# One core: token tiles in pairs, the first inner layer inside the recurrence, first turns between the outer products

**Trace summary.** One profiled execution on the slowest core, in us unless ns is written; L12 is line 12 of the kernel. 1 busy time (PEld: TensorE's weight loads), 2 busy tenths in 40 slices (PEclk: granted clock), 3 DMA queues, 4 the chain that ended last, 5 costly groups with the idle time before them and its releaser, 6 DMA issues.

```text
span 7121.3 us, 121880 instructions
## 1 busy us (share of the span) xinstructions
PE 6833.9 (96%) x47616; PEld 2391.7 (34%) x47616; DVE 6195.5 (87%) x12036; ACT 4750.9 (67%) x5959; POOL 211.5 (3%) x73
## 2 busy tenths in 40 slices
PE   6999999999899999999989999999999999999999
PEld 3222453223322245322342224532233222462223
DVE  7999749998799974999879997499978999659997
ACT  3777636777477763677747775367774777537777
POOL 0000000000000010000000001000000000000000
PEclk9999999999999999999999999999999999999999
DMA  5000012000400001100040000110104000021100
GB/s 160 19 19 1 1 45 63 19 19 13 131 19 19 1 1 56 52 19 19 13 131 19 19 1 1 62 46 19 31 10 122 19 19 1 1 67 41 27 23 13
DMA packets 186390, 242.94 MB, mean 34 GB/s; under 512 B 15552, under 2 KB 164032, under 8 KB 185792
## 3 DMA queue, kind: packets, MB, share of 16 engines
q1 hardware_dynamic: 185792, 234.91, 11.9%
HBM read 124.75 MB, written 109.05 MB: 33 GB/s over the span
## 4 chain that ended last, share of the span: by engine, by line
DVE 66%; PE 29%; ACT 2%; issue 2%; DVEq 0%; ACTq 0%
DVE pmax L1020 61%; PE ps L1517 5%; PE ps L1550 5%; PE ps L1376 4%; PE ps L1730 3%; PE ps L1539 2%; PE ps L1401 2%; PE ps L1606 2%; PE ps L1416 1%; PE ps L1580 1%; PE ps L1458 1%; ACT work L657 1%; PE ps L1367 1%; PE ps L1596 1%; DVE mrow L1012 1%
## 5 line engine op out<-in xcount | busy, mean ns | idle before, releaser
L1020 DVE TENSOR_REDUCE pmax<-ps 128x1 f32<-128x512 f32 x8192 | 5103.3, 684 | 98.7 <-PE ps L1539 53.0
L657 ACT ACTIVATE work<-ps 128x1024 f32<-128x1024 f32 x4096 | 4006.1, 1021 | 1214.0 <-PE ps L1517 1193.7
L1517 PE MATMUL ps<-work,k 64*128 64x512 bf16 (+1 forms) x16384 | 3204.4, 380 | 3.5 <-ACT work L657 2.1
L1539 PE MATMUL ps<-k,work 64*128 64x512 bf16 x8192 | 2782.8, 384 | 78.1 <-DVE pmax L1020 76.1
L1550 PE MATMUL ps<-work 128*32 128x512 f32 x16384 | 2182.6, 605 | 2.4 <-ACT work L657 2.4
L1517 PEld LDWEIGHTS ps<-work,k 64*128 64x128 bf16 (+1 forms) x16384 | 965.2, 94 | 2064.9 <-ACT work L657 1477.9
L1539 PEld LDWEIGHTS ps<-k,work 64*128 64x128 bf16 x8192 | 747.1, 93 | 1307.4 <-DVE pmax L1020 1031.1
L1550 PEld LDWEIGHTS ps<-work 128*32 128x32 f32 x16384 | 322.2, 108 | 496.7 <-issue 458.9
L1376 PE MATMUL ps<-work,wfc 128*128 128x512 f32 x512 | 223.2, 594 | 10.0 <-ACT work L565 10.0
L1730 PE MATMUL ps<-wmlp,work 128*128 128x256 f32 x1024 | 223.0, 379 | 0.0
L1041 DVE RECIPROCAL rden<-ps 128x16 f32<-128x16 f32 x128 | 32.8, 256 | 205.5 <-PE ps L1580 202.5
(11 more groups left out here) (149 smaller groups left out, 3391.2 us busy)
## 6 DMA issues: line engine op xcount, KB each, us to landing
q_lead<-work SPq DMA_DIRECT2D x128, 256.0 KB, 2.8
k<-k_lead SPq DMA_DIRECT2D x48, 512.0 KB, 6.6
work<-q_lead SPq DMA_DIRECT2D x48, 512.0 KB, 11.5
k_lead<-work SPq DMA_DIRECT2D x64, 256.0 KB, 2.8
q_rest<-work SPq DMA_DIRECT2D x64, 256.0 KB, 2.6
k_lead<-stage_words SPq DMA_DIRECT2D x64, 256.0 KB, 3.4
k<-k_rest SPq DMA_DIRECT2D x48, 256.0 KB, 7.7
work<-q_rest SPq DMA_DIRECT2D x48, 256.0 KB, 12.7
```

The source lines that it names most:

```text
L657: act.activation(prob[:, g % 2, 2 * half:2 * half + 2, :], ps[:, E_BANK + 2 * half:E_BANK + 2 * half + 2, :], ACT.Exp)\
L1020: ve.tensor_reduce(pmax[:, at:at + 1], ps[:, bank, :], AX.X, ALU.max).then_inc(max_free, 1)
L1517: return pe.matmul(ps[:, E_BANK + 2 * (h % LOW) + h // LOW, :], k6[rows, at_k:at_k + P], q6[rows, at_q:at_q + CH], start=not rest, stop=bo ...
L1539: pe.matmul(ps[:, bank, :], q6[lead_rows(h), at_q:at_q + P], k6[lead_rows(h), at_k:at_k + CH], start=True, stop=True).then_inc(max_ready, 1)
```

**Starting point.**

- time, median of 3 runs: 7118.49 us (7114.78 to 7124.27)
- the profiled execution: time 7123.09 us, span 7121.3 us
- TensorE (PE) busy: 6833.9 us, 96% of the span
- VectorE (DVE) busy: 6195.5 us, 87%
- ScalarE (ACT) busy: 4750.9 us, 67%
- the maxima, VectorE line 1020: 5103.3 us, 8192 of 684 ns
- chain of waits: VectorE 66% (line 1020: 61%), TensorE 29%, ScalarE 2%

**Computes.**

```python
# x: (4, 2048, 256)
def attn(x):                                    # "mixer" between the two ffn blocks
    normed = rms(x)
    k, v = normed @ Wk.T, normed @ Wv.T
    r = sigmoid(normed @ Wr.T)
    kv = (k * v).transpose(1, 0, 2)
    def step(state, kvt):
        return ew * state + kvt, state + eu * kvt
    _, wkv = scan(step, 0, kv)
    x = x + mixer_scale * (r * wkv @ Wo.T)
    h = leaky_relu(rms(x) @ Wfc.T, 0.5)         # 256 -> 1024, the first inner layer
    return x + mlp_scale * (h * h @ Wmlp.T)     # 1024 -> 256, the second
def ffn(x):                                     # 16 heads of 16, over 2048 tokens
    q, k, v = heads(Wq, bq), heads(Wk, bk), heads(Wv, bv)
    attn = softmax((q / norm(q) + emb) * softplus(temp) @ k.T / 4)
    h = attn @ v                                # back to (tokens, 256)
    gates = softmax(h @ Wr.T + br)              # top 3 of 15 kept, and a shared one
    sw = softmax(h @ Ws.T + bs)
    out = h * sum_of_masked_gates
    return out @ Wp.T + bp
x = x + 0.5 * ffn(layernorm(x))
x = x + attn(layernorm(x))
x = x + 0.5 * ffn(layernorm(x))
```

**Patch.**

- In the last steps of the ring the first 12 tiles are turned, turned back and projected in pairs (`beside_tail`), two tiles in each of the steps 1, 2, 3, 4, 6 and 7, where it was one tile in each of 12 steps. ScalarE copies a pair in one instruction, and the gates, the residual and the norms of chunks 0 to 2 move to earlier places in the streams.
- In the recurrence the first inner layer of chunks 0 and 1 (`up(0)`, `up(1)`) stands between `gather(3)`, `mix(2)`, `mix(3)` in TensorE's stream, and the `relu`, `square` and `hidden` that belong to it stand between the weights and the norms of ScalarE's and VectorE's streams. The hidden values have moved to buffers that are free by then.
- `second_norm`: VectorE keeps the refinement of the factors, and ScalarE writes the rows (`second_rows`).
- `late_turn`: the first two chunks of layer 1's input are turned before `down(2)` and `down(3)`, where chunk 0 was turned at the start of `ffn` and chunk 1 after the first keys.

```diff
@@ -280,9 +282,12 @@
 
         TAIL = NC * U - U - LEAD
         EARLY = (C - 1) * TPC
-        TURNS = EARLY + TPC // 2
-        LAST_Y = (7, 3)
-        assert U + LEAD >= EARLY + 4
+        TURNS = KT // 2
+
+
+        TURN_STEPS = (1, 2, 3, 4, 6, 7)
+        LAST_Y = (7, 1)
+        assert U + LEAD >= TURN_STEPS[-1] + 8 and 2 * len(TURN_STEPS) == EARLY
 
...
@@ -687,66 +694,67 @@
 
                 def between(step):
 
+                    if step == 5:
+                        gates_exp(0)
+                    if step == 8:
+                        gates_exp(1)
+                    if step == 11 and layer == 1:
+                        gates_exp(2)
+
+                def behind(step):
+
+                    t = pair_at(step - 2)
+                    if t is not None:
+                        read_y(t)
+                    back = pair_at(step - 1)
+                    if back is not None:
+                        turned_back(back)
+                    if t is not None:
+                        read_y(t + 1)
                     if layer == 0:
+                        if step == 8:
+                            seam_guess(b, 0)
+                        if step == 9:
+                            rms_guess(b, 0, ms_ready, rms_ready)
                         if step == 12:
-                            gates_exp(1)
-                        if step == 15:
                             seam_guess(b, 1)
-
-                def behind(step):
-
-                    if 0 <= step - 1 < EARLY:
-                        turned_back(step - 1)
-                    if 0 <= step - 2 < EARLY:
-                        read_y(step - 2)
-                    if step == 6:
-                        gates_exp(0)
-                    if layer == 0:
-                        if step == 9:
-                            seam_guess(b, 0)
-                        if step == 10:
-                            rms_guess(b, 0, ms_ready, rms_ready)
+                        if step == 13:
+                            gates_exp(2)
                         if step == 14:
                             transposed(b * C, nt_ps, nt_sb, n1_t, 0, 2)
-                        if step == 16:
                             rms_guess(b, 1, ms_ready, rms_ready)
-                        if step == 18:
-                            gates_exp(2)
+                        if step == 19:
+                            seam_guess(b, 2)
                     else:
                         for c in range(C):
-                            if step == c + 1:
+                            if step == (2, 3, 3, 5)[c]:
                                 ln_guess(b, c, s + 1)
-                        if step == 10:
-                            gates_exp(1)
-                        if step == 15:
-                            gates_exp(2)
 
                 for g in range(NC * U):
                     exp_half(g, 0)
                     if g >= TAIL:
                         between(g - TAIL)
                     exp_half(g, 1)
+                    if g >= TAIL:
+                        behind(g - TAIL)
                     if g % U == 0 and g >= U:
                         copy_out(g // U - 1)
-                    if g >= TAIL:
-                        behind(g - TAIL)
                 copy_out(NC - 1)
                 if layer == 0:
                     gather_k(b, 0, 0)
+                    rms_guess(b, 2, ms_ready, rms_ready)
                 turned_back(EARLY)
                 if layer == 0:
-                    seam_guess(b, 2)
+                    gather_k(b, 0, 1)
                 read_y(EARLY)
+                turned_back(EARLY + 2)
                 read_y(EARLY + 1)
-                turned_back(EARLY + 2)
-                if layer == 0:
-                    rms_guess(b, 2, ms_ready, rms_ready)
-                    transposed(b * C + 1, nt_ps, nt_sb, n1_t, 1)
+                if layer == 0:
+                    transposed(b * C + 1, nt_ps, nt_sb, n1_t, 1, 2)
                 read_y(EARLY + 2)
                 read_y(EARLY + 3)
                 if layer == 0:
                     gather_r(b, 0, 0)
-                    gather_k(b, 0, 1)
                     gather_r(b, 0, 1)
                 gates_exp(3)
 
...
 
 
-                def gather(c):
-                    for kt in range(KIN):
...
-                        act_steps.wait(act, b)
-                        act.activation(r_inv[:, kt, :], r_inv[:, kt, :], ACT.Exp, scale=-1.0,
-                                       bias=ln_shift[:, :]).then_inc(r_guess, 1)
+                def gather(c, kt):
+                    gather_k(b, c, kt)
+                    gather_r(b, c, kt)
+
+                def invert(c, kt):
+                    n = b * KIN * C + KIN * c + kt
+                    act.wait_ge(r_den, n + 1)
+                    if c >= 1:
+                        act.wait_ge(rw_ready, n - KIN + 1)
+                    act_steps.did(act.activation(r_inv[:, kt, :], rt[:, kt, c * CH:(c + 1) * CH], ACT.Ln,
+                                                 scale=2.0 ** -LN_RANGE))
+                    act_steps.wait(act, b)
+                    act.activation(r_inv[:, kt, :], r_inv[:, kt, :], ACT.Exp, scale=-1.0,
+                                   bias=ln_shift[:, :]).then_inc(r_guess, 1)
+
+                def second_guess(c):
+                    rms_guess(b, c, ms2_ready, rms2_ready)
+
+                def second_rows(c):
+
+                    act.wait_ge(rms2_refined, b * C + c + 1)
+                    for t in range(c * TPC, (c + 1) * TPC):
+                        last = act.activation(n1[:, t, :], x1[:, t, :], ACT.Copy, scale=msq[:, 1, t:t + 1])
+                    last.then_inc(n2_ready, 1)
+
+                def second_turned(c, bank=0):
+                    transposed(b * C + c, mt_ps, mt_sb, n1_t, c, bank)
+
+                def relu(c, j):
+                    n = HT * c + j
+                    act.wait_ge(fc_ps, b * HT * C + n + 1)
+                    if n >= 2:
+                        act.wait_ge(hid_ready, b * HT * C + n - 1)
+                    act.activation(z_relu[:, j % 2, :], ps[:, 2 + j % 4, :], ACT.Relu).then_inc(fc_relu, 1)
+
+                def square(c, j):
+                    act.wait_ge(fc_read, b * HT * C + HT * c + j + 1)
+                    if c >= 2:
+                        act.wait_ge(out_ps, b * 2 * C + 2 * (c - 1))
+                    act.activation(hid[c % 2][:, j, :], z_relu[:, j % 2, :], ACT.Square, scale=0.5)\
+                       .then_inc(hid_ready, 1)
 
                 transposed(b * C + 2, nt_ps, nt_sb, n1_t, 2)
-                invert(0)
-                gather_k(b, 1, 0)
-                gather_r(b, 1, 0)
+                invert(0, 0)
+                invert(0, 1)
                 seam_guess(b, 3)
-                gather_k(b, 1, 1)
-                gather_r(b, 1, 1)
+                gather(1, 0)
+                gather(1, 1)
                 rms_guess(b, 3, ms_ready, rms_ready)
-                invert(1)
-                gather(2)
+                invert(1, 0)
+                invert(1, 1)
+                gather(2, 0)
+                gather(2, 1)
+                squares(0)
                 transposed(b * C + 3, nt_ps, nt_sb, n1_t, 3)
-                squares(0)
-                invert(2)
-                rms_guess(b, 0, ms2_ready, rms2_ready)
-                gather(3)
+                second_guess(0)
+                invert(2, 0)
+                second_rows(0)
+                invert(2, 1)
+                gather(3, 0)
                 squares(1)
-                invert(3)
-                rms_guess(b, 1, ms2_ready, rms2_ready)
+                second_turned(0)
+                invert(3, 0)
+                gather(3, 1)
+                relu(0, 0)
+                invert(3, 1)
+                for j in range(1, HT):
+                    relu(0, j)
+                    square(0, j - 1)
...
@@ -1093,44 +1134,50 @@
                     link(residual(c), b)
                     statistics(b, x_res, c, a_var)
 
-                for t in range(7):
+                def next_statistics(c):
+                    ve.wait_ge(x_in[c], (b + 2) * 16)
+                    statistics(b, x_next, c, var_ready)
+
+                for t in range(8):
                     turned(t)
                     if layer == 1:
-                        if t < C:
-                            ve.wait_ge(x_in[t], (b + 2) * 16)
-                            statistics(b, x_next, t, var_ready)
-                        if t >= C - 1:
-                            sharpen(b, t - C + 1, s + 1)
+                        if t in (1, 3, 4, 6):
+                            next_statistics((1, 3, 4, 6).index(t))
+                        if t in (5, 7):
+                            sharpen(b, (5, 7).index(t), s + 1)
                 gates_in(0)
-                turned(7)
+                if layer == 1:
+                    sharpen(b, 2, s + 1)
                 gates(0)
                 turned(8)
-                if layer == 0:
```

(275 more changed lines are left out.)

144 lines of the change are left out of this document (28 added, 116 removed).

**Estimate beforehand.** Ring bound by VectorE and untouched; between rings VectorE leads until 2674 us, then TensorE alone. 13 + 3 = 16 us a batch, 64 us over four: 7118.5 - 64 = about 7055 us, 7026 to 7092 in 8 of 10 cases.

**After the run.** Change in run time: -0.74%.

The changed kernel takes 7069.99 us (median of 4 runs, 7066.74 to 7070.17), the kernel before 7121.23 us (4 runs, 7114.78 to 7124.27). The ratio is 0.9926, with a 95% interval of 0.9913 to 0.9938: 51 us, or 13 us a batch, are gone. The profiled execution of the changed kernel has a span of 7065.0 us, that of before 7121.3 us. Between these two lie 56 us, or 14 us a batch, so sums over their traces come out a little above the 13 us of the medians.

What follows compares the result with a forecast made beforehand.

Steps and rivals of the forecast that it cites:

- 18.8 us a batch at most: TensorE between 2620 and 2680 us, in the recurrence: 12.2 us idle plus 6.6 us of full-clock work lost.
- two thirds (13 us): Recurrence: two inner chunks of 14 us fill TensorE's idle time; 13 us of the 18.8 us expected back.
- I count nothing for the tail itself: Ring's last steps, TensorE busy 30.00 of 30 us: pairing keeps the same turns and projections on it, so nothing is counted.
- the way to a slower kernel: VectorE in the recurrence and TensorE in the tail wait 8 us a batch longer than saved: about 7150 us, slower 0.06.
- The earlier scan: Between the rings: norms of chunks 0 to 2 done sooner, so the first scan, at 2604 us, starts some microseconds earlier.
- The rows of the second norm: Recurrence: VectorE, which leads there, loses 16 rows of the 362 ns kind, about 6 us.
- The start of layer 1: From the second inner layer's end to the first query: first turns done earlier remove about 3 of 4.2 us.
- The first term: Recurrence: inner chunks put into TensorE's idle time, 13 us a batch.
- the second: Between the second inner layer and the first query: first turns done earlier, about 3 us a batch.
- The wait that was feared: Recurrence: VectorE waits longer for ScalarE's relus and guesses, part of the slower case of about 7150 us.

**Why the prediction was right, and which step failed.**

The forecast was 7055 us, 64 us faster, in a range of 7026 to 7092 us. Measured were 7070 us, 51 us faster. A batch is a fourth of that: 16 us forecast, 13 us measured.

**The main cause.** TensorE waited in the recurrence for VectorE, and a chunk of the first inner layer now runs in that wait. With this chunk put back behind the last two output matmuls of the recurrence (the mixes) and all else kept, the kernel took 7095.4 us instead of 7070.0. Half of the 51 us is this one move, 6.4 us a batch.

The forecast had this mechanism: TensorE stands idle or at half clock for 18.8 us a batch at most, two chunks of 14 us would be put there, and two thirds (13 us) would come back. The whole stretch from the last exponential to the second inner layer went from 116.3 to 106.2 us, so 10.1 us came back. Two things in that step were off. Only the first of the two chunks stands ahead of the last mixes; the second is behind them, as before. And the 18.8 us are too many: 6.6 of them were taken from a mean clock of 0.89 over 60 us, idle time included, but in the 13.6 us at half clock TensorE was busy only 9.9 us, so about 5 us of work were lost and the sum is 17 us. The share of two thirds was a guess.

**The step that failed: "I count nothing for the tail itself".** The tail is the ring's last steps, in which token tiles are turned and projected beside the last exponentials. The forecast took from TensorE's 30.00 busy of 30 us there that the same work in pairs takes the same time. But in pairs the second turn waits for VectorE to leave the one bank of turns, a part of PSUM, the memory that TensorE's results go to (1.6 us in a tail), and the second projection waits for ScalarE to read the first, behind an exponential of 1 us (2.2 us); before, TensorE's waits in a tail were 1.3 us in all. In the window taken from the tail its busy time fell from 30.00 to 27.4 of 30 us, and each of the two tails of a batch grew by 1.5 us: 3 us a batch, 12 us in all. With single tiles again, the gates and norms in their old places, and the rest of the change kept, the kernel took 7058.9 us. The forecast named the wait for the one bank, but only as the way to a slower kernel, and not in its sum.

**The earlier scan.** Forecast: norms done sooner start the first scan some microseconds earlier. It started 3.5 us earlier (11.9 us after the last exponential, from 15.4). What that is worth depends on what stands behind it. With the inner layer's chunk behind the mixes, the early scan came through: that kernel reached the second inner layer 112.6 us after the last exponential, 3.7 us sooner than before. With the chunk ahead of the mixes it was worth nothing: with single tiles and the late scan the stretch took 107.1 and 105.6 us in two batches, with pairs and the early scan 106.2 and 106.1. So the 6.4 us of the move and the 3.7 us of the scan fill the 10.1 us in one order of undoing, but they are not two independent gains.

**The rows of the second norm.** Forecast: about 6 us a batch off VectorE help, as VectorE leads there. (28 such rows kept VectorE busy 8.3 us, so 16 of them are nearer 5 us.) With the rows back on VectorE the kernel took 7066.0 us, the same within the spread of its runs (7063.1 to 7070.6). The stretch from the first scan to the second inner layer was even 2 us shorter. Once the inner layer stands inside the recurrence, VectorE is not what the end waits for; on ScalarE the rows became TensorE's longest wait there (2.4 us).

**The start of layer 1.** Forecast: 3 us a batch of a gap of 4.2 us. From the start of the second inner layer to the first maximum of layer 1 5.1 us were gained (118.2 to 113.1 us). The term was too small, as it took the gap for its own length. In the kernel before, the wait of 3.4 us was followed by queries at a granted clock of 0.50, 1.9 us each instead of 0.97. With three useless matmuls in that gap, and nothing moved, the kernel before went from 7120.0 to 7104.1 us. With the turns alone put back, the changed kernel took 7079.2 us, so that moving them is worth 9 us by the medians.

**The sum.** Forecast were 13 + 3 = 16 us a batch. The traces of the second batch have 10.1 + 5.1 us gained and 3 us lost; another 2 us lie between the last exponential and the next batch's first maximum (49.0 to 46.7 us). That is 14 us, as between the two profiled executions, where the medians have 13. The first term was too large by 3 us, the second too small by 2, the tail left out 3 and the last 2 us were not foreseen. That these errors partly cancel is luck. The last 2 us stay open. That stretch also took 47.4 us in one batch of the kernel before with six matmuls added elsewhere, where it had 6.8 us at half clock instead of 10.2, so part of them may be the clock.

The wait that was feared, VectorE waiting for ScalarE's relus, does exist (7.8 us in the recurrence). That VectorE had time to spare is shown by the rows of the second norm: with them added to it again, nothing got slower.

**The clock.** The mean granted clock of the profiled executions is 0.988 before and 0.991 after. With two levels, 1 and 0.5, that is about 171 us at half clock before (2 x 0.012 x 7121) and 127 us after, an estimate from rounded means. So about 22 us of the gain can be clock, and less where TensorE stood idle at half clock. The Trainium skill, page "TensorE: Matmul & The Clock Gate", section "What's actually happening", says that the slow state is the default and that activity releases it. This case's trace agrees for the gap at layer 1's start (0.50 behind it, 1.00 with it filled).

**What to carry to other kernels.**

Put independent matmuls into the longest wait of TensorE, and read that wait together with the granted clock behind it: a gap can cost more than its length (5.1 us a batch were gained where a wait of 3.4 us went), and even useless work in it can pay. A busy share of 100% says that the work fills the time in its present order; grouping the same work puts its round trips to other engines back to back, and with one bank each they became waits here. Before an early start of a chain is counted, see what that chain ends in: here 3.5 us came through in one order of TensorE's work and were waited away in the other.

**What was not expected of the hardware.**

More work made the kernel faster: 3 matmuls of 0.86 us a batch, 12 in all, took 16 us off 7120 us. And the slow stretch can come late: with the 5.6 us gap before the last mix filled, two waits of 0.8 and 1.1 us were followed by 3.4 us at half clock under the inner layer, and took back the 1.8 us that had been won. With layer 1's turns put back, the same wait of 3.4 us was followed by slow queries in three batches and by queries at full clock in one, where the slow stretch came 12 us later. Idle time, then, did not show up as a fixed price at the place where it stood.
